# Causal attention stage: where the later keys are set to zero

### Which function is being tuned?

```python
q = (q_in @ Wq.T + bq).reshape(B, S, H, D)      # B=8, S=512, H=16, D=16
k = (k_in @ Wk.T + bk).reshape(B, S, H, D)
v = (v_in @ Wv.T + bv).reshape(B, S, H, D)
scores = jnp.einsum('bqhd,bkhd->bhqk', q, k) * scale
causal = jnp.tril(jnp.ones((S, S), dtype=bool))
scores = jnp.where(causal[None, None], scores, -jnp.inf)
attn = jax.nn.softmax(scores, axis=-1)
ctx = jnp.einsum('bhqk,bkhd->bqhd', attn, v).reshape(B, S, E)
attn_out = ctx @ out_proj_w.T + out_proj_b
x1 = _layer_norm(x + attn_out, ln1_w, ln1_b)
```

### Which lines change?

The mask products of the transposed scores go, with the two small tiles that they read and the two transfers that filled them. The exponential is now taken of unmasked scores, and GpSimd writes zeros over the later keys in the diagonal blocks of PT, eight selects a group, which the products with V wait for. GpSimd's list in a group is put in a new order (`causal_group`), and `apply_weights` is cut in two. The mask on the scores that the maxima are taken from stays.

```diff
@@ -369,9 +368,6 @@
             for n in "qk":
                 sp.dma_start(w[n][:], ins["w" + n].rearrange("(c p) n -> p c n", p=P)).then_inc(w_in, 16)
                 sp.dma_start(bias[n][:], ins["b" + n]).then_inc(w_in, 16)
-            sp.wait_ge(mask_made, 8)
-            for m in (identh, mask_k):
-                sp.dma_start(m[HALF:P], m[0:HALF]).then_inc(mask_in, 16)
             yield "tables"
         else:
             load_x(0)
...
@@ -442,23 +438,19 @@
             for kc, at, n in part:
                 for e in range(2):
                     made = pe.matmul(out[e][:, at:at + n], KS[b % 2][rows(e, KT_ROWS), NPAIR * g + pr, kc * P:(kc + 1) * P],
-                                     QS[b % 2][rows(e, KT_ROWS), NPAIR * g + pr, S - n:S], start=kc == part[0][0], stop=not layer1,
+                                     QS[b % 2][rows(e, KT_ROWS), NPAIR * g + pr, S - n:S], start=kc == part[0][0], stop=kc == part[-1][0],
                                      skip_group_check=True)
-                    if not layer1:
+                    if kc == part[-1][0]:
                         made.then_inc(ring_ready, 1)
-                if layer1:
-                    for c in range(2):
-                        for e in range(2):
-                            made = pe.matmul(out[e][:, at:at + HALF * (c + 1)], identh[rows(e, HALF), c, :], mask_k[rows(e, HALF), c, 0:HALF * (c + 1)],
-                                             start=False, stop=c == 1, skip_group_check=True)
-                            if c == 1 and kc == part[-1][0]:
-                                made.then_inc(ring_ready, 1)
 
         def values(G, i):
             b, g = divmod(G, NG)
             kc = av_order[i]
             j, at, n = place[kc]
-            taken(pe, ("st", G, last_unit[kc], 1))
+            if layer1:
+                pe.wait_ge(zeroed, UNITS * G + last_unit[kc] + 1)
+            else:
+                taken(pe, ("st", G, last_unit[kc], 1))
             if i == 0 and G:
                 pe.wait_ge(ot_copied, G)
             if i == 0 and g == 0:
...
@@ -902,11 +893,13 @@
             pool.wait_ge(yve_made, b + 1)
             pool.tensor_tensor(yrstd[:], yve[:], mhalf[:], ALU.pow).then_inc(yrstd_ready, 1)
 
-        def apply_weights(b):
+        def scale_output(b):
             pool.wait_ge(y_normed, b + 1)
             lw = ln_w[:].unsqueeze(1).to_broadcast([P, TB, D])
+            pool.tensor_tensor(y[:], y[:], lw, ALU.mult).then_inc(y_scaled, 1)
+
+        def shift_output(b):
             lb = ln_b[:].unsqueeze(1).to_broadcast([P, TB, D])
-            pool.tensor_tensor(y[:], y[:], lw, ALU.mult).then_inc(y_scaled, 1)
             pool.wait_ge(y_scaled, b + 1)
             pool.tensor_tensor(X[:, TB * b:TB * (b + 1), :], y[:], lb, ALU.add).then_inc(x1_done, 1)
 
...
@@ -928,16 +921,55 @@
             pool.memset(KS[par][:].bitcast(F32), 1.0).then_inc(ones_set, 1)
 
         def set_masks():
-            for m in (identh, mask_k, mask_s):
-                pool.memset(m[:], 0.0).then_inc(mask_made, 1)
-            pool.wait_ge(mask_made, 3)
+            pool.memset(mask_s[:], 0.0).then_inc(mask_made, 1)
+            pool.wait_ge(mask_made, 1)
             pool.affine_select(out=mask_s[:, S - P:S], in_=mask_s[:, S - P:S], compare_op=ALU.is_ge, fill=-BIG, base=0,
                                pattern=[[-1, P]], channel_multiplier=1).then_inc(mask_made, 1)
-            for c in range(2):
-                pool.affine_select(out=identh[:, c, :], in_=identh[:, c, :], compare_op=ALU.not_equal, fill=1.0, base=HALF * c,
-                                   pattern=[[-1, P]], channel_multiplier=1).then_inc(mask_made, 1)
-                pool.affine_select(out=mask_k[:, c, :], in_=mask_k[:, c, :], compare_op=ALU.is_ge, fill=-BIG, base=-HALF * c,
-                                   pattern=[[1, P]], channel_multiplier=-1).then_inc(mask_made, 1)
+
+        def zero_later_keys(G, u):
+
+            part, _ = unit(u)
+            taken(pool, ("st", G, u, 1))
+            for kc, at, n in part:
+                block = PT[:, 2 * u:2 * u + 2, at:at + P]
+                made = pool.affine_select(out=block, in_=block, compare_op=ALU.is_ge, fill=0.0, base=0, pattern=[[0, 2], [1, P]], channel_multiplier=-1)
+            made.then_inc(zeroed, 1)
+
+        def causal_group(G, b, g):
+            rotated = g == 0 and b + 2 < NB
+            if g == 0 and b and b + 1 < NB:
+                split("k", b + 1, 0)
+            if g == 1 and b + 1 < NB:
+                split("k", b + 1, 1)
+            if rotated:
+                rstd_of(b + 2)
+            if G + 1 < GROUPS:
+                bounce_out(G + 1)
+            zero_later_keys(G, 0)
+            zero_later_keys(G, 1)
+            if g == 0 and b + 1 < NB:
+                split("q", b + 1, 1)
+            if g == 3 and b:
+                second_stage(b - 1)
+            if g == 3 and b + 2 < NB:
+                split("q", b + 2, 0)
+            if G + 1 < GROUPS:
+                bounce_in(G + 1)
+            zero_later_keys(G, 2)
+            if rotated:
+                rotate_even(b + 2)
+            if g == 1 and b + 1 < NB:
+                add_bo(b + 1)
+            zero_later_keys(G, 3)
+            zero_later_keys(G, 4)
+            if rotated:
+                rotate_odd(b + 2)
+            if g == 3 and b:
+                scale_output(b - 1)
+            zero_later_keys(G, 5)
+            if g == 3 and b:
+                shift_output(b - 1)
+            yield G, STEPS - 1
 
         if layer1:
             set_masks()
...
@@ -981,38 +1013,31 @@
             bounce_in(0)
         for G in range(GROUPS):
             b, g = divmod(G, NG)
+            if layer1:
+                yield from causal_group(G, b, g)
+                continue
             if g == 0 and b and b + 1 < NB:
                 split("k", b + 1, 0)
             if g == 1 and b + 1 < NB:
                 split("k", b + 1, 1)
-            if layer1 and g == 0 and b + 2 < NB:
-                rstd_of(b + 2)
             if G + 1 < GROUPS:
                 bounce_out(G + 1)
             if g == 0 and b + 1 < NB:
                 split("q", b + 1, 1)
-            if g == 1 and not layer1 and b + 2 < NB:
+            if g == 1 and b + 2 < NB:
                 rstd_of(b + 2)
-            if layer1 and g == 3 and b:
-                second_stage(b - 1)
             if g == 3 and b + 2 < NB:
                 split("q", b + 2, 0)
             if G + 1 < GROUPS:
                 bounce_in(G + 1)
-            if layer1 and g == 0 and b + 2 < NB:
-                rotate_even(b + 2)
-                rotate_odd(b + 2)
-            if layer1 and g == 1 and b + 1 < NB:
-                add_bo(b + 1)
-            if not layer1 and G:
+            if G:
                 add_output(G - 1)
-            if layer1 and g == 3 and b:
-                apply_weights(b - 1)
             yield G, STEPS - 1
         yield "tail"
         if layer1:
             second_stage(NB - 1)
-            apply_weights(NB - 1)
+            scale_output(NB - 1)
+            shift_output(NB - 1)
         else:
             add_output(GROUPS - 1)
```

More of the change, by code:

```diff
@@ L138, in mha_phase @@
         mask_s = k.sb("mask_s", [P, S])
-        identh, mask_k = (k.sb(n, [P, 2, P], BF16) for n in ("identh", "mask_k"))
         k.zone(*zones["work"])
@@ L205, in mha_phase @@
         roped, even_parts, odd_parts = [sem(f"roped{i}") for i in range(2)], sem("even_parts"), sem("odd_parts")
-        bo_ready, bo_added, mask_made, mask_in = sem("bo_ready"), sem("bo_added"), sem("mask_made"), sem("mask_in")
+        bo_ready, bo_added, mask_made, zeroed = sem("bo_ready"), sem("bo_added"), sem("mask_made"), sem("zeroed")
         small_in, tables_in = sem("small_in"), sem("tables_in")
@@ L228, in mha_phase @@
         AHEAD = {"q0": 2, "k0": 2, "q1": 1, "k1": 1, "V0": 1, "V1": 1, "xT0": 2, "xT1": 2}
-    NAV, LAST_UNIT = TB, max(unit_at.values())
+    NAV, LAST_UNIT, UNITS = TB, max(unit_at.values()), len(unit_at)
     COUNT = {n: len(at) - 1 for n, at in task_steps.items()}
@@ L574, in tensor @@
                 pe.wait_ge(w_in, 96)
-                pe.wait_ge(mask_in, 32)
             scores(1, u)
@@ L715, in vector @@
                 yield "rope", b
-            dve.wait_ge(mask_made, 8)
+            dve.wait_ge(mask_made, 2)
             for u in range(STEPS):
```

### Where does the old version spend its time?

How to read it: one execution, slowest core, us unless ns; L and a number is a source line. 1 busy time by engine, 2 the same in 40 slices (tenths; PEclk the granted TensorE clock), 3 DMA queues, 4 the chain that set the end, 5 groups by cost and what they waited for, 6 DMA issues and landing times.

```text
span 1985.3 us, 31507 instructions
## 1 busy us (share of the span) xinstructions
PE 1773.5 (89%) x10372; PEld 1106.1 (56%) x10372; DVE 1303.5 (66%) x3520; ACT 838.6 (42%) x1713; POOL 751.5 (38%) x960
## 2 busy tenths in 40 slices
PE   3899999998899999999888887889888898899996
PEld 2233333333358888888777674444444444477785
DVE  2677777776735555556667676666766667567775
ACT  1366666676742222222333432445554544522221
POOL 2222233322223334334432323435543632146666
PEclk8699999998789999999998998898998998899998
DMA  6533554435110000000011172344324423020000
GB/s 150 126 71 91 118 130 118 93 85 120 45 36 1 0 0 0 0 1 17 11 57 52 44 137 67 83 98 95 77 61 97 109 71 90 3 84 27 19 19 25
DMA packets 91343, 125.46 MB, mean 63 GB/s; under 512 B 13736, under 2 KB 45888, under 8 KB 91200
## 3 DMA queue, kind: packets, MB, share of 16 engines
q1 hardware_dynamic: 85056, 121.54, 26.0%
q0 software_dynamic: 6144, 2.12, 0.6%
HBM read 80.55 MB, written 42.99 MB: 62 GB/s over the span
## 4 chain that ended last, share of the span: by engine, by line
PE 65%; DVE 14%; DMA 7%; issue 5%; ACT 4%; POOL 3%; SPq 1%; DVEq 0%; POOLq 0%; ACTq 0%
PE banks L111 31%; PE banks L468 8%; PE banks L432 6%; PE banks L444 6%; PE banks L502 5%; PE banks L511 4%; DVE banks L643 4%; DMA A_QS<-A_scratch_m 3%; ACT A_PT L809 2%; DMA A_scratch_m<-A_MT 2%; PE banks L487 1%; PE banks L452 1%; DVE banks L1866 1%; DVE C_nmax L1868 1%; DMA A_KS<-A_scratch_k 1%
## 5 line engine op out<-in xcount | busy, mean ns | idle before, releaser
L647 DVE TENSOR_REDUCE A_nm<-banks 128x2 f32<-128x1024 f32 x256 | 310.3, 1223 | 148.2 <-PE banks L432 147.9
L809 ACT ACTIVATE A_PT<-banks 128x512 f32<-128x512 f32 x512 | 277.9, 595 | 173.4 <-PE banks L444 170.3
L643 DVE CUSTOM_DVE_ANT_0 banks<-banks,D_mask_s 128x128 f32<-128x128 f32 (+3 forms) x512 | 240.3, 515 | 141.9 <-PE banks L432 140.9
L809 ACT ACTIVATE D_PT<-banks 128x512 f32<-128x512 f32 (+1 forms) x384 | 181.1, 523 | 225.3 <-PE banks L452 223.7
L111 PE MATMUL banks<-B_w_hi,B_x_hi 128*128 128x512 f32 x512 | 206.2, 403 | 1.4 <-DVE A_o_tmp L676 1.4
L111 PE MATMUL banks<-B_w_hi,B_x_lo 128*128 128x512 f32 x512 | 204.1, 399 | 0.0
L111 PE MATMUL banks<-B_w_lo,B_x_hi 128*128 128x512 f32 x512 | 203.8, 398 | 0.0
L1463 DVE SCALAR_TENSOR_TENSOR all_X<-banks,B_gates,all_X 128x256 f32 (+1 forms) x160 | 77.0, 481 | 143.8 <-PE banks L111 142.8
L432 PEld LDWEIGHTS banks<-A_KS,A_QS 48*128 48x128 f32 x512 | 51.8, 198 | 201.2 <-issue 152.6
L1615 POOL TENSOR_TENSOR B_acc_b<-B_acc_b,B_scaled 128x256 f32<-128x256 f32 x160 | 118.6, 741 | 117.3 <-ACT B_scaled L1558 109.4
L432 PE MATMUL banks<-A_KS,A_QS 48*128 48x512 f32 x512 | 136.2, 529 | 25.5 <-DMA A_KS<-A_scratch_k 21.1
(11 more groups left out here) (305 smaller groups left out, 3848.3 us busy)
## 6 DMA issues: line engine op xcount, KB each, us to landing
A_QS<-A_scratch_q SPq DMA_DIRECT2D x32, 256.0 KB, 3.9
A_KS<-A_scratch_k SPq DMA_DIRECT2D x32, 256.0 KB, 6.8
D_QS<-D_scratch_q SPq DMA_DIRECT2D x32, 256.0 KB, 3.9
D_KS<-D_scratch_k SPq DMA_DIRECT2D x32, 256.0 KB, 6.9
all_X<-in_x_dram SPq DMA_DIRECT2D x8, 512.0 KB, 7.9
A_c_t<-in_ctxT_dram SPq DMA_DIRECT2D x8, 512.0 KB, 9.1
A_scratch_q<-A_q_hi SPq DMA_DIRECT2D x16, 256.0 KB
A_scratch_q<-A_q_lo SPq DMA_DIRECT2D x16, 256.0 KB
```

What stands on the lines that cost most here:

```text
L643: made = dve.tensor_tensor_reduce(s_ps[:, buffer(i), e, 0:n], s_ps[:, buffer(i), e, 0:n], mask_s[:, S - n:S], -1.0, BIG, ALU.add, ALU.min, ...
L647: dve.tensor_reduce(nm[:, G % 2, :].rearrange("p (e u) -> p e u", e=2)[:, :, u], s_ps[:, i % 2, :, 0:n], axis=AX.X, op=ALU.max, negate=Tru ...
L809: act.activation(PT[:, 2 * u + e, 0:n], ring[:, bank_of[key], 0:n], ACT.Exp, scale=DH ** -0.5).then_inc(act_took, 1)
```

### How long did it take before?

| what | value |
|---|---|
| median of three runs | 1977.7 us |
| lowest and highest run | 1971.28, 1982.25 us |
| profiled execution, its own time | 1987.12 us |
| its span | 1985.3 us |
| TensorE busy | 1773.5 us, 89% |
| VectorE busy | 1303.5 us, 66% |
| ScalarE busy | 838.6 us, 42% |
| GpSimd busy | 751.5 us, 38% |
| mean granted TensorE clock | 0.93 of full speed |

### Faster or slower?

Run time went up by 2.4%.

| what | before | after |
|---|---|---|
| median, and number of runs | 1979.97 us, 4 | 2029.1 us, 4 |
| lowest and highest | 1971.28, 1987.19 us | 2022.93, 2029.99 us |
| ratio, 95% interval | | 1.0243, 1.0196 to 1.0291 |
| profiled execution, its own time | 1987.12 us | 2029.75 us |
| its span | 1985.3 us | 2028.0 us |

The change makes the kernel 49 us slower. In the profiled executions 38 of the 43 us of span lie in stage D.

A forecast was written before the change was run, and what follows sets the result against it. The prediction took the causal attention stage to be bounded mostly by TensorE, in turn with VectorE. Its sum was 1977.7 - 21.6 (mask products) + 5 (late load) + 2 (other chains) = 1963 us, range 1946 to 1985 us.

The forecast's parts named there:

- The saving that was to stand against this, 21.6 us: Causal attention stage: removing 1,024 mask products, 4.3% of the chain of waits over 502 us, saves at most 21.6 us.
- has room: GpSimd in the causal attention stage, busy 209.75 of 502 us, can take 256 added selects, 115 us in all.
- 5 us for a late load: First group of each batch: GpSimd's queue order moves the load of the maxima by some 3 us; 5 us over seven batches.
- 2 us for other chains: Causal attention stage: chains of waits that come up beside the old one add 2 us.
- come a few steps after the exponentials: Causal attention stage: products with V follow a few steps after the exponentials, given beside GpSimd's room; no size of its own.
- two selects behind the rotation: First group of a batch, GpSimd's queue: the rotation stands ahead of two selects; no separate size given.
- about 49 us: TensorE time of the removed mask products in the causal stage: 256 fours at 0.19 us each, not all gained.
- The selects' own size: GpSimd, causal stage: each select of 256 elements per partition takes 0.45 us, 3.6 us a group.
- The strongest way to the other side: Delayed loads and selects stop TensorE 46 us against 21.6 saved, giving 2002 us; slower by over 0.5% had chance 0.14.

### Why was the prediction wrong?

The main cause: GpSimd does the selects in order with its long work, and in the first and fourth group of each batch that work comes in their way. In first groups the zeros are late and TensorE waits for them; in fourth groups TensorE waits for row maxima whose copy on VectorE is held beside GpSimd's addition. With the selects awaited the kernel took 2029.1 us, with them gone 1986.0 us, with as many selects made into a spare tile that nothing waits for 1976.3 us, and with all of them kept and awaited but three pieces of long work moved to other groups 1985.7 us. The saving that was to stand against this, 21.6 us, is not seen in the time of the whole kernel.

**GpSimd "has room", so that TensorE's wait for the selects was put at nothing in the sum: this step failed.** The prediction read the room from a mean, 209.75 us busy of 502, and added only 5 us for a late load and 2 us for other chains; the awaited selects cost 42 to 43 us. A first group before the change had GpSimd busy 13.77 us of 15.97, and eight selects of 0.41 us are 3.3 us more. A fourth group had 10.83 of 14.97 us. After the change first groups took 20.3 us instead of 16.8 and fourth groups 16.7 instead of 14.75 (means over seven batches). With the selects awaited in the second and third groups only, and made into a spare tile in the others, the kernel took 1976.3 us. What was missing is a turn at the right time and not GpSimd's time in sum: with all selects made into a spare tile GpSimd was busy 13.2 us in a first group, as against 13.5 us in the changed kernel, and the group took 16.7 us (means over seven batches).

**The products with V "come a few steps after the exponentials": a distance on TensorE's list, not on GpSimd's.** In a first group three rotation operations of 1.3 us each stand ahead of the last four selects and three more ahead of the very last (the prediction spoke of two selects behind the rotation), and TensorE waited 2.06 and then 1.55 us. Over the stage it waited 20.3 us for the selects, 12 times, always in a group with a rotation. A second part is the wait for the maxima, which rose from 24.8 to 30.7 us in all, and in the fourth groups from 8.3 to 21.3 us over six batches. All of TensorE's waits between the stage's first and last copy of outputs rose from 58 to 85 us, while the stage grew by 38 us. The rest of that growth stands beside a lower clock of the stage, 0.82 instead of 0.91; what the clock alone cost is not shown. With the mask products put back beside the awaited selects the clock of the stage was 0.88 and the waits were again 85 us, and the stage was no shorter, 530.2 us against 528.3.

**That GpSimd's work would lengthen VectorE's: not in the sum.** A copy of 16 maxima that takes 0.175 us alone took 2.38 us in four fourth groups and 2.95 us in a fifth, each beside GpSimd's addition of the norm's bias. Over the same six batches the copies of the fourth groups rose from 1.1 to 12.7 us. That the copies are held is shown; how much of the 49 us is theirs alone is not, since no run took them away without also changing the wait for the selects.

**The late load of the maxima, 5 us: not there.** TensorE waited 6.4 us for that load before and 2.1 us after. The prediction took the addition of the norm's bias for new ahead of the store of the maxima; it stood ahead of that store before the change too.

**The saving of up to 21.6 us from the mask products: as a bound it held, and in the whole kernel nothing of it was seen.** With no select in either kernel, the medians are 1983.6 us with the products and 1986.0 us without; with the selects awaited, 2025.2 and 2029.1 us. In the stage itself the work did go. Where the clock was full through a whole group, a third group took 15.91 us with the products and 15.40 us without. In the profiled executions of the two kernels without selects the stage was 17 us shorter without the products (496.3 and 478.8 us from the first copy of outputs to the last; the kernel before had 490.1), though its clock was lower, 0.90 and 0.89, and though TensorE's waits in it grew from 57 to 64 us. Outside the stage the same executions lost it again. Up to the first copy they took 1243.2 and 1250.7 us, which is within what all the profiled kernels show there (1241.9 to 1252.1 us). Behind the last copy, mostly in stage E, they took 244.7 and 252.1 us, at a clock of 0.96 and 0.92, with the same instructions. Over all of ten executions the median clock is 0.932 with the products (0.929 to 0.939) and 0.919 without (0.912 to 0.921): TensorE with less to do was granted less. The Trainium skill, "TensorE: Matmul & The Clock Gate", Part 1, says that activity is what releases the throttle; the two medians agree in direction. That the lower clock took back the saving is a possible reading and not shown; within stage D, where the products were, the profile speaks against it, and why stage E was slower stays open.

**The products' engine time, "about 49 us": nearly twice too much.** It took 0.19 us for four products from one piece of the chain, at 1464.88 us, where the granted clock was 0.50. Where the clock is full, as in most of the stage, four take 0.10 us, so that 256 fours are about 26 us (an estimate from this line of the chain before the change):

```profile
1440.06 0.10 PE banks L452 x4
```

The sum did not use the 49 us, but the prediction's reading that more than half of the products' time lies beside other waits rests on them.

**The selects' own size was nearly right**: 0.45 us was estimated, 0.414 us measured. That reordering alone costs nothing is shown as well: the new order with the products and no select took 1983.6 us against 1982.4 before.

**The strongest way to the other side named the mechanism in part**: late loads and selects stop TensorE, 3 us in first groups and 1 us in the others, 46 us in all. The measured 42 and 43 us for awaited selects are near it, partly by luck. The loads were not late; first groups grew by 3.5 us and fourth by 1.9, the second by 0.9, and the third shrank by 0.8. It was given too little weight, and its end at 2002 us was too low by the saving that did not come.

### What carries over to other kernels?

Before work goes to an engine that is idle on average, count its load in each stretch of the schedule, and against that stretch's period: 42% of a stage can be 86% of one group (13.77 of 15.97 us). An engine that only served others becomes critical as soon as the main engine waits for something in the middle of its list; move the long operations to light stretches, which brought back 43 us here, or put the awaited operation ahead of them, which was not tried. When a time is read from one piece of a chain, look up the clock of that moment: the same four products took 0.19 us at half clock and 0.10 us at full. And compare both the stage and the whole kernel for work removed from TensorE: here a stage that was 17 us shorter left the whole kernel's median no lower, and its median clock was.

### What was not expected of the hardware?

A copy of 16 elements on VectorE could be held for 13 times its own length. In five fourth groups it began with GpSimd's addition of 2.33 us. In four of them it took 2.38 us and ended 0.03 us behind the addition, though GpSimd's next operation had begun by then. In the fifth it was held over that operation too: it began at 1577.06 us, passed the start of GpSimd's operation at 1579.38 and ended at 1580.01, just ahead of the one at 1580.06. The Trainium skill, "SBUF — State Buffer", "Who interferes with whom", says that a `cast` on VectorE can take the port pair shared with GpSimd, in a mode that uses both ports, that whoever issues first then has the pair for its whole instruction, and that the other blocks fully. The trace agrees, with 175 ns alone and 2.38 us beside the addition; the one copy of 2.95 us was held over a second instruction as well. The maxima themselves, a custom reduction on scores in PSUM, stayed at a mean of 718 ns for 128x512 in both kernels.

Over the whole kernel TensorE's median clock was 0.013 lower when a thousand small products, whose results were 4.3% of the chain, were left out. Ten executions of each kernel do not overlap: the highest without them, 0.921, is below the lowest with them, 0.929. In the profiled executions part of it lies in stage E, which has no such products in either kernel (0.96 and 0.92).
